# One twelve-column power on GpSimd in place of two, with an add that places four of its results

## The edit

The two powers of a step become one instruction over pow_in's twelve columns into pow_out, which grows to twelve columns. The four results of group c-1 are then added to zero into rows by a second instruction, which waits for the first. The reader of dinv, shift1 and xhat take their columns four further on. Where only one of the two groups exists, the instruction covers its columns alone.

```diff
-        pow_out = sb("pow_out", [P, 2 * T])
+        pow_out = sb("pow_out", [P, 3 * T])
...
-            def powers1(g):
-
-                pool.wait_ge(stat, g.n + 1)
-                after(pool, xhat_act, g.n)
-                after(pool, xhat_ok, g.n)
-                pool.tensor_tensor(pow_out[:], pow_in[:, T:3 * T], minus_half[:], ALU.pow).then_inc(pow1, 1)
-
-            def powers2(g):
-
-                pool.wait_ge(stat, g.n + 3)
-                pool.tensor_tensor(rows[:, g.slot, :, C_RSTD], pow_in[:, 0:T], minus_half[:, 0:T], ALU.pow
-                                   ).then_inc(pow2, 1)
+            def powers(nxt, one):
+
+                if nxt:
+                    pool.wait_ge(stat, nxt.n + 1)
+                    after(pool, xhat_act, nxt.n)
+                    after(pool, xhat_ok, nxt.n)
+                else:
+                    pool.wait_ge(stat, one.n + 3)
+                cols = slice(0 if one else T, 3 * T if nxt else T)
+                pool.tensor_tensor(pow_out[:, cols], pow_in[:, cols], minus_half[:, cols], ALU.pow).then_inc(pow1, 1)
+                if one:
+                    pool.wait_ge(pow1, one.n + 3)
+                    pool.tensor_tensor(rows[:, one.slot, :, C_RSTD], pow_out[:, 0:T], zero[:], ALU.add).then_inc(pow2, 1)
...
-                if g := group(k, c + 1):
-                    powers1(g)
-                if g := group(k, c - 1):
-                    powers2(g)
+                if group(k, c + 1) or group(k, c - 1):
+                    powers(group(k, c + 1), group(k, c - 1))
...
-                    dve.scalar_tensor_tensor(dinv[:, nxt.slot2], deg[:, nxt.slot2], 0.0, pow_out[:, T:2 * T],
+                    dve.scalar_tensor_tensor(dinv[:, nxt.slot2], deg[:, nxt.slot2], 0.0, pow_out[:, 2 * T:3 * T],
```

More of the change, by code:

```diff
@@ L79, in moe_gnn_kernel @@
         group_tokens = sb("group_tokens", [P, T])
-        minus_half = sb("minus_half", [P, 2 * T])
+        minus_half = sb("minus_half", [P, 3 * T])
+        zero = sb("zero", [P, T])
         pace = sb("pace", [1, 1])
@@ L384, in _ @@
             pool.memset(group_tokens[:], float(GT))
+            pool.memset(zero[:], 0.0)
             pool.memset(pace[:], 0.0)
@@ L667, in normalize1 @@
                     last = act.activation(xhat[:, t], x_in[:, g.slot, t], ACT.Identity, bias=shift1[:, t:t + 1],
-                                          scale=pow_out[:, t:t + 1])
+                                          scale=pow_out[:, T + t:T + t + 1])
                 last.then_inc(xhat_act, 1)
@@ L926, in normalize_tile @@
                         last = dve.tensor_scalar(xhat[:, t], x_in[:, nxt.slot, t], mean1[:, t:t + 1],
-                                                 pow_out[:, t:t + 1], ALU.subtract, ALU.mult)
+                                                 pow_out[:, T + t:T + t + 1], ALU.subtract, ALU.mult)
                         if t == DVE_TILES - 1:
@@ L939, in choose_and_normalize @@
                     after(dve, agg_ok, nxt.n - 1)
-                    dve.scalar_tensor_tensor(dinv[:, nxt.slot2], deg[:, nxt.slot2], 0.0, pow_out[:, T:2 * T],
+                    dve.scalar_tensor_tensor(dinv[:, nxt.slot2], deg[:, nxt.slot2], 0.0, pow_out[:, 2 * T:3 * T],
                                              ALU.not_equal, ALU.mult).then_inc(dinv_ok, 1)
                     after(dve, xhat_act, nxt.n)
-                    dve.scalar_tensor_tensor(shift1[:], mean1[:], -1.0, pow_out[:, 0:T], ALU.mult, ALU.mult
+                    dve.scalar_tensor_tensor(shift1[:], mean1[:], -1.0, pow_out[:, T:2 * T], ALU.mult, ALU.mult
                                              ).then_inc(shift1_ok, 1)
```

## The computation

```python
def _layernorm(x, axis=-1, eps=1e-05):
    m = jnp.mean(x, axis=axis, keepdims=True)
    v = jnp.var(x, axis=axis, keepdims=True)
    return (x - m) / jnp.sqrt(v + eps)
...
    degree = jnp.sum(adj_matrix, axis=-1)
    d_inv_sqrt = jnp.power(degree, -0.5)
    d_inv_sqrt = jnp.where(jnp.isinf(d_inv_sqrt), 0.0, d_inv_sqrt)
    norm_adj = adj_matrix * d_inv_sqrt[:, :, None] * d_inv_sqrt[:, None, :]
    transformed = jnp.einsum('bnf,of->bno', node_features, W) + b
    output = jnp.einsum('bnm,bmo->bno', norm_adj, transformed)
    return jax.nn.relu(output)
...
    H = jax.nn.gelu(xf @ W1 + b1, approximate=False)
    probs = jax.nn.softmax((H @ Wg + bg) / TEMP, axis=-1)
    assign = jnp.argmax(probs, axis=-1)
    for e in range(Wd.shape[0]):
        y = H @ Wd[e] + bd[e]
        sel = (assign == e)[:, None]
        out = out + jnp.where(sel, probs[:, e:e + 1] * y, 0.0)
...
  x = x + _L0_gnn_ref(_layernorm(x, axis=-1), adj, L0_gnn_W, L0_gnn_b)
  x = x + _L0_ffn_ref(_layernorm(x, axis=-1), ...)
```

## Where the time went without the edit

| what | value |
|---|---|
| median of 3 runs | 557.47 us |
| span of the profiled execution | 554.8 us |
| TensorE busy, whole span | 503.3 us (91%) |
| VectorE busy, whole span | 431.2 us (78%) |
| GpSimd busy, whole span | 364.0 us (66%) |
| TensorE busy, 176 to 230 us | 54.00 of 54.00 us |
| VectorE busy, 176 to 230 us | 50.18 of 54.00 us |
| GpSimd busy, 176 to 230 us | 45.98 of 54.00 us |
| granted TensorE clock, 176 to 230 us | 1.00 |
| power of 8 columns, L410 | 32 times, mean 1672 ns |
| scatter to the table, L427 | 128 times, mean 1006 ns |

### Profiler output for the unedited kernel

One profiled execution on the slowest core, in us unless ns is written; L12 is line 12 of the kernel. 1 busy time (PEld: TensorE's weight loads), 2 busy tenths in 40 slices (PEclk: granted clock), 3 DMA queues, 4 the chain that ended last, 5 costly groups with the idle time before them and its releaser, 6 DMA issues.

```text
span 554.8 us, 15108 instructions
## 1 busy us (share of the span) xinstructions
PE 503.3 (91%) x3489; PEld 408.9 (74%) x3490; DVE 431.2 (78%) x1935; ACT 361.5 (65%) x819; POOL 364.0 (66%) x417
## 2 busy tenths in 40 slices
PE   1689999999999999999970799999999999999992
PEld 1567777767776777777640599999999999999992
DVE  5689999979998989999733577777777777777762
ACT  1578988978987888988850455555555555555550
POOL 3235888878887888888774065546666666665664
PEclk9999999999999999999995699999999999999997
DMA  4952233233233333211113333322322222233110
GB/s 124 293 140 84 84 109 118 75 104 106 80 108 88 99 107 118 78 35 37 44 45 95 79 89 81 84 72 77 88 79 81 78 82 75 80 83 85 42 39 16
DMA packets 68944, 48.28 MB, mean 87 GB/s; under 512 B 8964, under 2 KB 64521, under 8 KB 68882
## 3 DMA queue, kind: packets, MB, share of 16 engines
q1 hardware_dynamic: 57920, 29.17, 20.2%
q0 software_dynamic: 8448, 17.52, 9.3%
q10 hardware_dynamic: 2514, 0.92, 0.7%
HBM read 29.42 MB, written 18.66 MB: 87 GB/s over the span
## 4 chain that ended last, share of the span: by engine, by line
PE 65%; POOL 17%; issue 9%; DVE 5%; DMA 2%; ACT 1%; DVEq 0%; ACTq 0%; SPq 0%; POOLq 0%
POOL table L427 10%; PE ps_h L607 6%; PE ps_h L608 6%; PE ps_h L609 6%; PE ps_f L617 5%; PE ps_g L617 5%; PE ps_a L617 5%; PE ps_u L617 5%; PE ps_f L499 4%; POOL pow_out L410 3%; PE ps_x L598 3%; PE ps_u L509 3%; PE ps_g L539 3%; PE ps_h L527 3%; PE ps_h L528 3%
## 5 line engine op out<-in xcount | busy, mean ns | idle before, releaser
L455 POOL DMA_INDIRECT out_dram<-result,token x136 | 135.3, 995 | 78.8 <-DVE result L1068 50.4
L760 ACT ACTIVATE hidden<-ps_h,b_col 128x512 f32<-128x512 f32 x136 | 93.3, 686 | 91.7 <-PE ps_h L609 91.5
L427 POOL DMA_INDIRECT table<-rows,index x128 | 128.7, 1006 | 35.6 <-issue 35.3
L710 ACT ACTIVATE hidden<-ps_h,b_col 128x512 f32<-128x512 f32 x128 | 89.6, 701 | 8.1 <-PE ps_h L529 8.1
L410 POOL TENSOR_TENSOR pow_out<-pow_in,minus_half 128x8 f32<-128x8 f32 x32 | 53.5, 1672 | 39.3 <-DVE pow_in L901 38.9
L607 PE MATMUL ps_h<-yhat_hi,w_hi 128*128 128x512 f32 x136 | 65.5, 482 | 1.7 <-DVE yhat_lo L1030 1.5
L527 PE MATMUL ps_h<-x2hat_hi,w_hi 128*128 128x512 f32 x128 | 58.5, 457 | 4.7 <-issue 2.7
L608 PE MATMUL ps_h<-yhat_lo,w_hi 128*128 128x512 f32 x136 | 54.5, 401 | 0.0
L609 PE MATMUL ps_h<-yhat_hi,w_lo 128*128 128x512 f32 x136 | 54.3, 400 | 0.0
L687 ACT ACTIVATE feats<-ps_f,dinv 128x128 f32<-128x128 f32 x128 | 36.5, 368 | 23.5 <-PE ps_f L499 23.5
L528 PE MATMUL ps_h<-x2hat_lo,w_hi 128*128 128x512 f32 x128 | 50.7, 396 | 0.0
(11 more groups left out here) (138 smaller groups left out, 1237.4 us busy)
## 6 DMA issues: line engine op xcount, KB each, us to landing
rows_b<-table SPq DMA_DIRECT2D x132, 69.5 KB
x_in<-in_x_dram SPq DMA_DIRECT2D x32, 256.0 KB, 3.1
adj_in<-in_adj_dram SPq DMA_DIRECT2D x32, 256.0 KB, 3.7
out_dram<-result,token POOLq DMA_INDIRECT x136, 2.4
wd_sb<-in_L_ffn_Wd_dram SPq DMA_DIRECT2D x4, 512.0 KB, 8.4
table<-rows,index POOLq DMA_INDIRECT x128, 2.6
bd_all<-in_L_ffn_bd_dram SPq DMA_DIRECT2D x1, 512.0 KB, 7.0
table<-filler SPq DMA_DIRECT2D x5, 69.5 KB, 3.7
```

Of the source, the lines that this page charges most:

```text
L427: pool.indirect_dma_start(table, bass.IndirectOffsetOnAxis(ap=index[:, g.slot, t:t + 1], axis=0), rows[:, g.slot, t], None).then_inc(scatt ...
L455: pool.indirect_dma_start(out_rows, bass.IndirectOffsetOnAxis(ap=token[:, q.slot, t:t + 1], axis=0), result[:, q.slot, t], None, bounds_ch ...
L710: act.activation(hidden[:, 0, c], ps_h[c % 2][:], ACT.Gelu, bias=b1_col[:, c:c + 1]).then_inc(h_sb, 1)
L760: act.activation(hidden[:, q.slot2, c], ps_h[c % 2][:], ACT.Gelu, bias=b1_col[:, c:c + 1]).then_inc(bh_sb, 1)
```

## Expected

TensorE paced groups at 8.13 us; the ring through VectorE and the power would pass it at 8.38, 0.25 us over 22 to 26 groups, plus some tenths at the end; taken as 5.2 us, giving 562.7 us (559.0 to 565.5).

## Measured

Slower: a run takes 1.7% more time than it did.

The changed kernel takes 566.88 us (median of 4 runs, 565.94 to 567.76) where the kernel before took 557.54 us on the same chip: a ratio of 1.017, with a 95% interval of 1.0148 to 1.0192. It is slower, and above the range that was forecast. The profiled execution spans 564.1 us, 9.3 us more than before. A later set of runs of the same kernel on another chip gave 568.31 us beside 558.77 us, ratio 1.0176 (1.0134 to 1.0217).

What follows compares the result with a forecast made beforehand.

Steps and rivals of the forecast that it cites:

- the joined power takes 2.34 us: GpSimd's power in the token stage: at 0.17 us a column, twelve columns should take about 2.34 us.
- VectorE's idle time doesn't hide the wait: Token stage, VectorE before dinv: 0.70 us idle against 0.45 available, so a group takes 8.38 us, not 8.13.
- the way would grow by only 0.03 us: Rival, pow_in to dinv: steady idle nearer 0.67 us, way 2.45 to 2.48, kernel 558.4 us; within 0.3% given 0.17.
- GpSimd stays inside its period: GpSimd in the token stage: joined power, small add and its wait need about 2.6 us instead of 2.65.

## Review

### Why the prediction had the side right and the size wrong

The forecast was 562.7 us, 559.0 to 565.5, with slower as the likely side. The kernel takes 566.88 us against 557.54, a loss of 9.3 us where 5.2 were forecast.

**The main cause of the loss** is the later return to VectorE. dinv, shift1 and xhat, the VectorE work that takes GpSimd's results, used to wait for a power of eight columns (1.68 us), and now wait for one of twelve (2.30 us). VectorE works in order and had only about 0.45 us of idle time a step. So the loop that runs from VectorE's statistics over pow_in, which they write, and GpSimd's power to dinv and back to the statistics became longer than the 8.09 us that a step took on average before. With the twelve-column power kept and the small add left out, GpSimd idled 0.74 to 0.95 us ahead of the power in most steps, yet a step still took 8.21 to 8.27 us in most cases. The 25 steps in the middle of the token stage took 212.46 us against 206.55: 5.9 us of the 9.1 to 9.6 us that the changed kernel loses over the same steps in two executions. A second run shows the same from the other side. In the kernel before, with only the order of the two powers exchanged and GpSimd's work unchanged, the results came 1.0 us later, nearly all steps took 8.56 to 8.77 us, and the kernel 574.55 us against 559.69 on the same chip.

**Right: the joined power takes 2.34 us.** It took 2.30.

**Right in kind: VectorE's idle time doesn't hide the wait. By luck in size.** The forecast was 8.38 us a step in place of 8.13, 5.5 to 6.5 us in all. Without the add the loss was 5.9 us, but with other terms: the 23 ordinary steps grew from 8.09 to 8.28 us on average, 4.4 us, and the two steps that hold a turn of the program's loop, which the forecast did not treat apart, brought 1.6 us. The likelihood that the way would grow by only 0.03 us, so that the kernel stays at 558.4 us, did not come true: in the late steps of the changed kernel VectorE waited 0.81 us for the power.

**Wrong: GpSimd stays inside its period.** This is the step that failed. The forecast set 2.6 us for power, wait and add against 2.65 us for two powers, took GpSimd to be idle for 0.26 us in each step, and dropped it from the sum. Three things were otherwise. The idle time was read from two steps: in 11 of the 25 steps of the kernel before, the power started within 0.03 us of the end of the last scatter. The add runs 0.20 us but cost more: in the changed kernel the first scatter starts 3.14 to 3.24 us after the power where it started 2.99 us after it, as the gap ahead of it grew from 0.17 to between 0.38 and 0.49 us. With the eight-column and the four-column power split again and the add kept, it moved out to 3.53 us, so the add costs GpSimd 0.54 us. And with this shift VectorE's add over 512 columns falls on the third scatter, which took about 1.19 us or more in 22 of the 25 steps, against 6 of 25 before; without the small add it took 0.96 us in all of them. Together GpSimd's own cycle rose from about 7.85 us to between 8.28 and 8.32 us, which is longer than the 8.09 us of an average step before. The forecast priced the add by its run time, and not by its wait, the gap that follows it, and what the shifted scatters run into.

**Missed: a VectorE instruction held by a scatter.** m_within is a short instruction of VectorE just ahead of the one that releases the power. In 11 of the 25 steps of the changed kernel it is held until close to the end of GpSimd's fourth scatter and takes 0.24 to 0.42 us for 0.16. The kernel before has 10 such steps, but there TensorE set the pace (busy for all of 176 to 230 us). In the changed kernel it is busy for 51.93 of these 54.00 us, and the steps follow the power. With m_within moved ahead by one instruction, the late steps fell from 8.52 to 8.30 us, and the 25 steps took 213.35 us, 2.3 to 2.8 us less.

**The sum.** 5.9 us without the add, 213.35 - 212.46 = 0.9 us more with the add but m_within moved, and 2.3 to 2.8 us more with m_within in its place make 9.1 to 9.6 us. The three terms come from single traces of separate kernels, so each is good to some tenths of a microsecond only, and they depend on the order in which they are taken. The 8.30 us left with m_within moved are GpSimd's own cycle, since in most steps its power then starts 0.02 to 0.05 us after its last scatter ends. VectorE's loop and GpSimd's cycle are thus two limits of nearly the same length, and removing one leaves the other. The run with the split powers shows it: VectorE had its results early, GpSimd's cycle was 8.38 us or more, and the 25 steps took 219.77 us.

What stays open: why the gap ahead of the first scatter grows once a short instruction that waits stands before it. And no run had both loops short at once, with the power still joined, so it is not shown that the step would then be what it was. The attempt to hide VectorE's wait behind the gate instructions made dinv later instead, since those instructions wait for one another.

### What to carry to other kernels

Joining two instructions saves an overhead on their engine, but the first result then comes as late as the last. Before joining, find who waits for the first result, and compare its mean idle time in a step with the added delay; here 0.63 us of delay against 0.45 us of idle time led to the main part of the loss. Price a small dependent instruction on GpSimd by how far the next long one moves (0.54 us here), not by its run time (0.20 us). Count how often an engine that seems to have room really idles, over many steps and not in one or two. When two engines' cycles come to the same length, look for instructions of the one that start inside long ones of the other.

### What the runs showed of the hardware that was not expected

A scatter that GpSimd issues and some VectorE instructions get in each other's way. VectorE's side, in a step of the changed kernel (the fourth scatter, and m_within, a TENSOR_SCALAR with input and output in SBUF):

```profile
253.31 0.96 POOL L430 DMA_INDIRECT table<-rows,index  x1 [0.30 <-issue]
...
253.86 0.38 DVE L900 TENSOR_SCALAR m_within<-m_sq 128x8 f32<-128x8 f32 x1
```

m_within started 0.55 us into the scatter and ended at 254.24, just ahead of the scatter's end at 254.27. Over all traces of this case it took 0.15 to 0.18 us where it started up to 0.49 us into a scatter. Started at 0.51 to 0.52 us it took 0.16 us in most steps and 0.42 in others, and from 0.55 us on it was always held, until about 0.93 us after the scatter's start. The TENSOR_TENSOR and SCALAR_TENSOR_TENSOR instructions that started in the second half of a scatter showed hardly any such hold.

GpSimd's side, in the timeline of the kernel before (x1's add over 512 columns, two inputs in SBUF, and a scatter):

```profile
209.36 0.68 DVE L855 TENSOR_TENSOR rows<-agg,x_in 128x512 f32<-128x512 f32 x1
209.54 1.32 POOL L427 DMA_INDIRECT table<-rows,index  x1 [0.31 <-issue]
```

and with the add's start at the scatter's start, in the kernel with the split power:

```profile
193.79 0.68 DVE L860 TENSOR_TENSOR rows<-agg,x_in 128x512 f32<-128x512 f32 x1
193.79 1.51 POOL L434 DMA_INDIRECT table<-rows,index  x1 [0.30 <-issue]
```

Undisturbed, such a scatter takes 0.96 us. Both fit 0.96 us plus the time from 0.13 us after the scatter's start to the end of VectorE's add: 210.04 - 209.67 = 0.37, together 1.33 against 1.32 us; 194.47 - 193.92 = 0.55, together 1.51 against 1.51 us. The 0.13 us is fitted to such rows and is an estimate. The same holds in a step of the changed kernel, where the add ran from 251.50 to 252.17 and the scatter started at 251.81: 252.17 - 251.94 = 0.23, together 1.19 against 1.19 us. The order of the two starts decides. Where the add started 0.08 us or more after the scatter, the scatter took 0.95 to 0.98 us in 131 of 133 cases, though the add ran beneath it, and the add took its 0.66 to 0.69 us; so it was in 23 of the 25 steps of the kernel with the two powers exchanged, with the add 0.22 to 0.24 us behind. For starts within 0.05 us of each other both outcomes occur.

The Trainium skill, in "SBUF — State Buffer", section "Who interferes with whom", says that VectorE and GpSimd share one pair of SBUF ports as an exclusive lock, that tensor_scalar can take it, that the one to issue first keeps it for its whole instruction and that the other "fully blocks". The 0.38 us of m_within agree with a lock, but not with one held for the whole scatter, as the same instruction started 0.43 us into one took 0.16 us. The section also says that a VectorE instruction with two SBUF inputs contends with a GpSimd instruction that reads SBUF; the 1.19, 1.32 and 1.51 us of the scatters agree with that, if a scatter counts as one that reads SBUF, which no run here shows. It infers besides that a tensor_tensor does not hold back the making of descriptors; the same scatters go against that here, and the measurement decides.
